# Projection stage: eight heads in the first pass and row tiles transposed on TensorE

**Trace summary.** The page is one execution under the profiler, slowest core; times in us unless marked ns, Lnnn a source line. Parts: engine busy times, 40 slices in busy tenths (PEclk is TensorE's granted clock), DMA queues, the critical chain, the costliest instruction groups (busy, mean ns, idle before and its releaser), DMA issues. The chain is left out here.

```text
span 3587.7 us, 38386 instructions; the slowest of 8 cores (3548.7 to 3587.7 us)
## 1 busy us (share of the span) xinstructions
PE 3211.2 (90%) x14464; PEld 1390.8 (39%) x14464; DVE 1013.5 (28%) x1651; ACT 909.7 (25%) x1060; POOL 157.1 (4%) x282
## 2 busy tenths in 40 slices
PE   2877799999999599999999664899999999999999
PEld 0322344444444233333333321344444444444444
DVE  1544332232232011111111222235445344320000
ACT  2344200000000266666666211111111111100000
POOL 0000010010000000000000000000000000000000
PEclk8988899999999799999999876999999999999999
DMA  9799964554433721112220123544444444445663
GB/s 209 200 215 214 216 167 148 144 155 151 127 118 131 185 64 40 41 43 54 53 53 1 71 88 110 101 77 76 77 76 78 75 78 75 79 86 126 121 126 82
DMA packets 177699, 388.40 MB, mean 108 GB/s; under 512 B 92512, under 2 KB 117088, under 8 KB 151920
## 3 DMA queue, kind: packets, MB, share of 16 engines
q0 software_dynamic: 49520, 172.02, 25.2%
q1 hardware_dynamic: 114688, 188.76, 20.0%
q10 hardware_dynamic: 13312, 25.17, 1.9%
HBM read 427.85 MB, written 75.50 MB: 140 GB/s over the span
## 5 line engine op out<-in xcount | busy, mean ns | idle before, releaser
L228 PE MATMUL psP<-wslot,xT 128*128 128x512 bf16 x2048 | 479.7, 394 | 149.4 <-DMA xT<-lnsb 149.4
L460 ACT ACTIVATE expT<-psS 128x1024 bf16<-128x1024 f32 x512 | 520.4, 1023 | 237.3 <-PE psS L425 237.3
L232 PE MATMUL psP<-xT,wslot 128*128 128x512 bf16 x2560 | 567.2, 381 | 11.7 <-ACT Vb L332 11.7
L681 PE MATMUL ps<-l,w 128*128 128x512 bf16 x2048 | 465.6, 381 | 33.0 <-DMA l<-s_ln2T 33.0
L688 PE MATMUL ps<-l,w 128*128 128x512 bf16 x2048 | 462.9, 379 | 0.0
L706 PE MATMUL ps<-w,hT 128*128 128x512 bf16 x2048 | 442.2, 379 | 0.0
L232 PEld LDWEIGHTS psP<-xT,wslot 128*128 128x128 bf16 x2560 | 251.6, 98 | 318.4 <-issue 20.6
L228 PEld LDWEIGHTS psP<-wslot,xT 128*128 128x128 bf16 x2048 | 205.2, 101 | 415.3 <-issue 193.2
L441 PE MATMUL psSum<-expT,ones 128*128 128x512 bf16 x1024 | 304.2, 378 | 48.7 <-ACT expT L460 43.3
L425 PE MATMUL psS<-Qp,Kp 128*128 128x512 bf16 x1024 | 300.8, 381 | 37.0 <-DMA Vp<-s_v 37.0
L681 PEld LDWEIGHTS ps<-l,w 128*128 128x128 bf16 x2048 | 200.8, 98 | 277.0 <-issue 37.3
(11 more groups left out here) (78 smaller groups left out, 1419.4 us busy)
## 6 DMA issues: line engine op xcount, KB each, us to landing
w<-wgu POOLq DMA_DIRECT2D x64, 1024.0 KB, 8.1
xT<-s_xT SPq DMA_DIRECT2D x24, 2048.0 KB, 8.5
xin<-x SPq DMA_DIRECT2D x32, 1024.0 KB, 7.1
w<-wdc POOLq DMA_DIRECT2D x32, 1024.0 KB, 8.2
s_xT<-xT POOLq DMA_DIRECT2D x8, 2048.0 KB, 16.7
s_v<-Vb ACTq DMA_DIRECT2D x32, 512.0 KB, 9.6
Kp<-s_k SPq DMA_DIRECT2D x32, 512.0 KB, 8.4
Vp<-s_v SPq DMA_DIRECT2D x8, 2048.0 KB, 15.3
```

The source lines that it names most:

```text
L228: m = t.matmul(psP[t_ % 8][:, :], X[:, q0:q0 + 128], W[:, hc * 512:(hc + 1) * 512], start=(hc == 0), stop=(hc == NHC - 1))
L232: m = t.matmul(psP[t_ % 8][:, :], W[:, c0:c0 + 128], X[:, hc * 512:(hc + 1) * 512], start=(hc == 0), stop=(hc == NHC - 1))
L460: a.activation(out=expT[n % 4][:, :], in_=psS[n % 2][:, :], func=AF.Exp, scale=float(ESC)).then_inc(exped, 1)
L681: m = t.matmul(ps[2 * (n % 4)][:, :], w[it % NW][:, hc * 128:(hc + 1) * 128], l2[:, hc * QR + r * 512:hc * QR + (r + 1) * 512], start=(hc ...
```

**Old kernel.**

| what | before |
|---|---|
| times of three runs, us | 3580.39, 3909.51 (the median), 4148.77 |
| the profiled execution's own time, us | 3589.3 |
| its span on the slowest core (core 3), us | 3587.7 |
| spans of the 8 cores, us | 3548.7 to 3587.7 |
| granted TensorE clock of the cores, share of full | 0.959 to 0.965 |
| TensorE matmul busy | 3211.2 us (90%) |
| VectorE busy | 1013.5 us (28%) |
| ScalarE busy | 909.7 us (25%) |
| HBM read / written | 427.85 / 75.50 MB |

**Computes.**

```python
def _layernorm(x, axis=-1, eps=1e-5):
    m = jnp.mean(x, axis=axis, keepdims=True)
    v = jnp.var(x, axis=axis, keepdims=True)
    return (x - m) / jnp.sqrt(v + eps)

def attn(x, wq, wk, wv, wo):              # x: (2, 4096, 2048), 16 heads of 128
    xq = _rope_apply((x @ wq.T).reshape(b, s, h, hd), cos, sin)
    xk = _rope_apply((x @ wk.T).reshape(b, s, h, hd), cos, sin)
    xv = (x @ wv.T).reshape(b, s, h, hd)
    scores = jnp.einsum('bqhd,bkhd->bhqk', xq, xk) / jnp.sqrt(hd)
    probs = jax.nn.softmax(scores, axis=-1)
    out = jnp.einsum('bhqk,bkhd->bqhd', probs, xv).reshape(b, s, d)
    return out @ wo.T

def ffn(x, w_gate, w_up, w_down):         # 2048 -> 8192 -> 2048
    h = jax.nn.silu(x @ w_gate) * (x @ w_up)
    return _sparsify_2to4(h) @ w_down     # of each 4 values the 2 largest magnitudes stay

x = x + attn(_layernorm(x), wq, wk, wv, wo)
x = x + ffn(_layernorm(x), w_gate, w_up, w_down)
```

**Patch.** The projection stage now has three passes: the first computes eight heads (groups 0 and 1) and the other two four heads each. The weights have six slots instead of four. The row tiles are transposed by TensorE against an identity matrix into two PSUM buffers of 128x1024 bfloat16, and VectorE copies them into `xT`; the projection keeps six PSUM buffers instead of eight. The tiles are ordered in groups of four (six with queries), one for each row tile of the first pass; the transposes of the row tile four ahead stand after the second tile of such a group, and the normalising runs five ahead. The position tables move to GpSimd's queue, and the store of `xT` to SyncE's. The identity is loaded at the start instead of in the attention stage. The three later stages are otherwise the same.

```diff
-    NG = H // 4
-    NX = 4
+    NX, NL = 4, 3
+    NP = 6
     xin = [sb(f"xin{i}", D, F32) for i in range(NX)]
-    ln = [sb(f"lnsb{i}", D) for i in range(3)]
+    ln = [sb(f"lnsb{i}", D) for i in range(NL)]
     xT = [sb(f"xT{i}", NHC * 512) for i in range(2)]
-    w = [sb(f"wslot{i}", NHC * 512) for i in range(4)]
+    w = [sb(f"wslot{i}", NHC * 512) for i in range(6)]
     cosF, sinF = ([sb(f"{n}{i}", 512, F32) for i in range(2)] for n in ("cosF", "sinF"))
     rc, rs, ic, is_ = (sb(n, 512, F32) for n in ("rcos", "rsin", "icos", "isin"))
...
-    psP = [sc.enter_context(nc.psum_tensor(f"psP{i}", [128, 512], F32)) for i in range(8)]
-    stat = const["stat"]
+    psP = [sc.enter_context(nc.psum_tensor(f"psP{i}", [128, 512], F32)) for i in range(NP)]
+    psT = [sc.enter_context(nc.psum_tensor(f"psTl{i}", [128, 1024], BF16)) for i in range(2)]
+    stat, ident = const["stat"], const["ident"]
 
     x_in = [sem(f"p1_x{i}") for i in range(NX)]
-    summed, squared, varied, rooted, biased, applied, own = (
-        sem(f"p1_{n}") for n in ("sum", "sq", "var", "std", "nb", "ln", "own"))
-    turned = [sem(f"p1_t{i}") for i in range(4)]
+    summed, squared, varied, rooted, biased, applied, own, turned, copied = (
...
-    def tiles_of(blk):
-        first = ["v0", "v1", "v2", "v3", "k0R", "k0I", "k1R", "k1I"]
-        later = ["k0R", "k0I", "v0", "v1", "k1R", "k1I", "v2", "v3"]
-        own_rows = ["q0R", "q0I", "q1R", "q1I"] if blk < 2 else []
-        return first, later, own_rows
-
-    tiles = []
-    for g in range(NG):
+    SLOT = {(0, "v"): 0, (0, "k"): 1, (1, "v"): 2, (1, "k"): 3, (0, "q"): 4, (1, "q"): 5,
+            (2, "k"): 4, (2, "v"): 5, (2, "q"): 0, (3, "k"): 1, (3, "v"): 2, (3, "q"): 3}
+    PASSES = ((0, 1), (2,), (3,))
+
+    quads = []
+    for ps_, groups in enumerate(PASSES):
         for blk in range(NBK):
-            first, later, own_rows = tiles_of(blk)
-            for kind in (first if g == 0 else later) + own_rows:
-                tiles.append((g, blk, kind))
+            if ps_ == 0 and blk == 0:
+                for kinds in (("v0", "v1", "v2", "v3"), ("k0R", "k0I", "k1R", "k1I")):
+                    for g in groups:
+                        quads.append((ps_, blk, [(g, k) for k in kinds]))
+                for g in groups:
+                    quads[2 + g][2].extend((g, k) for k in ("q0R", "q0I", "q1R", "q1I"))
+                continue
+            for g in groups:
+                for j in range(2):
+                    kinds = [f"k{j}R", f"k{j}I", f"v{2 * j}", f"v{2 * j + 1}"]
+                    if blk < 2:
+                        kinds += [f"q{j}R", f"q{j}I"]
+                    quads.append((ps_, blk, [(g, k) for k in kinds]))
+    tiles = [(ps_, blk, g, kind, qd) for qd, (ps_, blk, ts) in enumerate(quads) for g, kind in ts]
     NTL = len(tiles)
-    last_of_block, last_of_kind, first_of_kind = {}, {}, {}
-    for t_, (g, blk, kind) in enumerate(tiles):
-        last_of_block[g, blk] = t_
+    last_of_block, last_of_kind, first_of_kind, first_of_block = {}, {}, {}, {}
+    v_index, half_index, v_of_block = {}, {}, {}
+    for t_, (ps_, blk, g, kind, qd) in enumerate(tiles):
+        last_of_block[ps_, blk] = t_
+        first_of_block.setdefault((ps_, blk), t_)
         last_of_kind[g, kind[0]] = t_
         first_of_kind.setdefault((g, kind[0]), t_)
-    v_index, half_index = {}, {}
-    for t_, (g, blk, kind) in enumerate(tiles):
         if kind[0] == "v":
             v_index[t_] = len(v_index)
+            v_of_block.setdefault((g, blk), []).append(t_)
         else:
             half_index[t_] = len(half_index)
-    pairs = [t_ for t_ in range(NTL) if tiles[t_][2][-1] == "R"]
+    pairs = [t_ for t_ in range(NTL) if tiles[t_][3][-1] == "R"]
+    v_blocks = sorted(v_of_block, key=lambda gb: v_of_block[gb][3])
...
         @block.gpsimd
         def _(p):
-            load_weight(p, 0, "v")
-            load_weight(p, 0, "k")
-            load_weight(p, 0, "q")
-            load_weight(p, 1, "k")
-            pair = 0
-            for g in range(NG):
-                for blk in range(NBK):
-                    n = NBK * g + blk
-                    if g == 0:
-                        for t4 in range(4):
-                            p.wait_ge(turned[t4], 16 * (blk + 1))
-                        p.dma_start(out=d["s_xT"][blk], in_=xT[n % 2][:, :]).then_inc(xT_out[n % 2], 16)
-                    if g + 1 < NG and blk == 2:
-                        p.wait_ge(projected, last_of_kind[g, "q"] + 1)
-                        load_weight(p, g + 1, "v")
-                    while pair < len(pairs) and tiles[pairs[pair]][:2] == (g, blk):
-                        kind = tiles[pairs[pair]][2]
-                        p.wait_ge(roped, 2 * pair + 2)
-                        dst = d["s_k" if kind[0] == "k" else "s_q"][2 * g + int(kind[1])]
-                        for c in range(2):
-                            p.dma_start(out=dst[c, :, blk * 512:(blk + 1) * 512],
-                                        in_=KQ[pair % 2][c][:, :]).then_inc(kq_out[pair % 2], 16)
-                        pair += 1
-                if g + 1 < NG:
-                    p.wait_ge(projected, last_of_block[g, NBK - 1] + 1)
-                    load_weight(p, g + 1, "q")
-                    if g + 2 < NG:
-                        load_weight(p, g + 2, "k")
+            def load_tables(n):
+                ps_, blk = divmod(n, NBK)
+                if n >= 2:
+                    p.wait_ge(mults, 2 * rope_count(*divmod(n - 2, NBK)))
+                for tab, name in ((cosF, "cosT"), (sinF, "sinT")):
+                    p.dma_start(out=tab[n % 2][:, :],
+                                 in_=d[name][:, blk * 512:(blk + 1) * 512]).then_inc(tab_in[n % 2], 16)
+
+            for gk in ((0, "v"), (1, "v"), (0, "k")):
+                load_weight(p, *gk)
+            load_tables(0)
+            load_tables(1)
+            for gk in ((1, "k"), (0, "q"), (1, "q")):
+                load_weight(p, *gk)
+            for pair, t_ in enumerate(pairs):
+                ps_, blk, g, kind, qd = tiles[t_]
+                if t_ == first_of_block[0, 2]:
+                    for gk in ((2, "k"), (2, "v")):
+                        p.wait_ge(projected, last_of_kind[gk[0] - 2 if gk[1] == "k" else 1, "q"] + 1)
+                        load_weight(p, *gk)
+                if t_ == first_of_block[1, 0]:
+                    p.wait_ge(projected, last_of_block[0, NBK - 1] + 1)
+                    for gk in ((2, "q"), (3, "k"), (3, "v"), (3, "q")):
+                        load_weight(p, *gk)
+                p.wait_ge(roped, 2 * pair + 2)
+                dst = d["s_k" if kind[0] == "k" else "s_q"][2 * g + int(kind[1])]
+                for c in range(2):
+                    p.dma_start(out=dst[c, :, blk * 512:(blk + 1) * 512],
+                                in_=KQ[pair % 2][c][:, :]).then_inc(kq_out[pair % 2], 16)
+                n = NBK * ps_ + blk
+                if pair + 1 == rope_count(ps_, blk) and n + 2 < NBK * 3:
+                    load_tables(n + 2)
             for i in range(2):
                 p.wait_ge(kq_out[i], 32 * len(range(i, len(pairs), 2)))
 
...
                     sp.wait_ge(applied, i - NX + 1)
                 sp.dma_start(out=xin[i % NX][:, :], in_=d["x"][i * 128:(i + 1) * 128, :]).then_inc(x_in[i % NX], 16)
...
-            def load_tables(n):
-                blk = n % NBK
-                if n >= 2:
-                    sp.wait_ge(mults, 2 * len([t_ for t_ in pairs if t_ <= last_of_block[divmod(n - 2, NBK)]]))
-                for tab, name in ((cosF, "cosT"), (sinF, "sinT")):
-                    sp.dma_start(out=tab[n % 2][:, :],
-                                 in_=d[name][:, blk * 512:(blk + 1) * 512]).then_inc(tab_in[n % 2], 16)
-
-            for i in range(NX):
+            load_x(0)
+            sp.dma_start(out=ident[:, :], in_=d["ident"][:, :]).then_inc(const["id_in"], 16)
+            for i in range(1, NX):
                 load_x(i)
-            load_tables(0)
-            load_tables(1)
-            for i in range(NT):
-                blk, t4 = divmod(i, 4)
-                sp.wait_ge(applied, i + 1)
-                if blk >= 2 and t4 == 0:
-                    sp.wait_ge(projected, last_of_block[0, blk - 2] + 1)
-                    sp.wait_ge(xT_out[blk % 2], 16 * (blk // 2))
-                sp.dma_start_transpose(
-                    out=xT[blk % 2][:, :].rearrange("p (c q) -> p c q", q=512)[:, :, t4 * 128:(t4 + 1) * 128],
-                    in_=ln[i % 3][:, :]).then_inc(turned[t4], 16)
-                if i + NX < NT:
-                    load_x(i + NX)
-                if t4 == 3 and blk >= 2:
-                    load_tables(blk)
-            for n in range(NBK, NBK * NG):
-                blk = n % NBK
+            for i in range(NX, NT):
+                load_x(i)
+                blk, t4 = divmod(i - NX, 4)
+                if t4 == 3:
```

(198 more changed lines are left out.)

**Estimate beforehand.** The prediction took TensorE to fill the projection stage, with first-pass waits for transposed rows removed: 45 + 995 + 40 + 28 + 25 + 10 = 1143 us instead of 1191, so 3589 less 48 gives about 3540 us, range 3495 to 3585.

**Effect.** Run time went down by 1.0%.

The changed kernel took 3556.4 us (median of ten runs), the kernel before 3587.8 us; both medians hold runs in which the cores of a die showed a lower clock, and without those the changed kernel lies at 3540 to 3545 us in nearly all runs. Its time is 0.9895 of the time before, 95% interval 0.9871 to 0.9919. Of some 3583 us that is 38 us less, with 29 to 46 as the bounds.

A forecast was written before the change was run, and what follows sets the result against it.

The forecast's parts named there:

- before the first tile: Start of the projection stage: 45 us before the first tile, as in the kernel before (45.75 us).
- 288 tiles at 3.453 us: Projection stage on TensorE: 288 tiles of bare matmul at 3.45 us a tile, 995 us.
- TensorE transposes: 512 transposes added on TensorE in the projection stage: 1.3 us for a row tile, some 40 us in all.
- waits for weights in block 0: First pass, block 0: six weights wanted instead of three, the fifth landing near 120 us, about 28 us of stall.
- start of the second pass: Four weights go out ahead of key stores; queries want theirs after four tiles and stores hold VectorE: 25 us.
- block borders: Projection stage, at the borders of blocks: another 10 us.
- ScalarE and VectorE had been close to the limit: First pass: with two projection tiles per head group beside each row tile, both engines are no longer close to the limit.
- The way to a slower kernel: VectorE, blocked on key stores behind weights at both loads, holds normalising and copies: 60 us more, ending at 3600 us.

**Why the prediction held, and which of its terms were off.**

**The main cause.** The kernel got 38 us faster (ratio 0.9895, 0.9871 to 0.9919) because its first pass no longer waits for the supply of transposed rows: of 149.4 us of such waits on core 3, 1.6 us are left. With the transposing DMAs that supply took 11.2 us for 128 rows, with the DMA engines full (87.5% of their time by SyncE's queue and 23.6% by GpSimd's, from 250 to 430 us), while four heads have 6.9 us of matmul for them. The change cures this twice. Eight heads in the first pass give 13.8 us of matmul for each row tile; TensorE transposes take the work off the DMA, and the supply falls to 8.4 us or less. Each alone is enough: with eight heads and the DMA transposes kept, the kernel took 3532 to 3540 us; with four heads and TensorE transposes, once the query tiles stood last in their blocks again and the position tables no longer behind three weights, 3524 to 3527 us. The changed kernel with both takes 3541 (on the chip of the four-head run; the eight-head run was on another). So the gain isn't the sum of two parts, and beside eight heads the TensorE transposes cost 25 us of TensorE's time and save only a wait of 9.4 us.

**The gain that was given back.** The first two groups of heads are done 64 us earlier on a middle core (81.6 us on core 3), and 27 us are lost at the start of the second pass. 13.5 us are a wait for the queries' weight, wanted after four tiles instead of eight. 7.8 us are PSUM buffers that VectorE could not empty, because it waited up to 31.2 us for a key store that stood in GpSimd's queue behind four weight loads of 4.2 MB. Of the other 5.6 us, 5.1 are matmul at a lower granted clock after these two gaps: 64 matmuls took 16.8 and 16.3 us instead of 14.0, and the granted clock is the last but two of these columns (window, busy time of each engine, clock, DMA share, GB/s):

```profile
540.00:630.00 90.00, 85.97 (x411) 39.24 (x408) 23.89 (x38) 7.76 (x13) 10.98 (x17) 0.99 0.46 126
630.00:720.00 90.00, 72.73 (x313) 31.81 (x314) 23.87 (x38) 3.58 (x6) 9.80 (x17) 0.86 0.78 143
```

The prediction named both waits and took 25 us for them. With the three loads of the last pass issued later and the query tiles last in their blocks, both vanished, and the kernel took 3518 us beside 3541 for the changed kernel on the same chip.

**Term by term**, against a stage end forecast at 1143 us and measured at 1136 us on core 3:

| term | forecast, us | measured, us |
|---|---|---|
| before the first tile | 45 | 55.9 |
| 288 tiles at 3.453 us | 995 | 995 |
| TensorE transposes | 40 | 25 (28 row tiles at 0.89; the first four lie in the idle start) |
| waits for weights in block 0 | 28 | 25.3 (23.9 + 1.5) |
| start of the second pass | 25 | 21.3 (13.5 + 7.8) |
| block borders | 10 | 2.6 |
| slow clock after gaps | none | 10 (32, 96, 64 and 64 matmuls in 9.8, 23.2, 16.8 and 16.3 us, at full clock 7.1, 20.9, 14.0 and 14.0) |

The measured terms add up to 1135 us. Some terms were too small (21 us for the start and the clock) and others too large (29 us for the transposes, the borders and the weights), so that the stage end was met within 7 us is partly luck.

- The 45 us before the first tile were copied from the kernel before, where they ended with a transposed row. With that gone, the first value weight ends them, at 55.9 us: the rows were transposed by 36 us and TensorE then waited 20.4 us. What failed is the step that kept the old start time although what had set it was removed. The first 90 us move 234 GB/s with the DMA engines at a share of 1.04, so work taken off them there is only replaced.
- The transposes were priced at 1.3 us a row tile, from a stretch partly at a low clock where 128 of them were busy for 16.2 us, and all 32 row tiles were counted. In a gapless stretch 16 take 0.89 us, or 56 ns each, and the first four row tiles are transposed while TensorE has nothing else to do.
- A slow clock after gaps was left out. After the 23.9 us gap 96 matmuls took 23.2 us, and at full clock they take 20.9.
- The gain was forecast as 48 us and is 38, or 41 if the profiled execution of 3568 us is left out. The forecast took all that the stage gains as gained by the kernel, since the stages behind are unchanged. On core 3 the stage ended 55 us earlier, but the span is only 42 us shorter: the attention stage begins after a wait of 42.7 us for its stored values instead of 37.0, and what follows took 2366.8 us instead of 2359.8 (2358 to 2364 us on the other cores of both kernels). The forecast also started from the slowest core of one execution. Its stage ended at 1191 us, a middle core's at 1173, with shorter waits for rows (134.0 us on core 0 against 149.4), and the change takes away just these waits.
- The step that was wrong in its reason: the forecast said that ScalarE and VectorE had been close to the limit in the first pass. With TensorE transposes at four heads both do the same work for each row tile, VectorE the copies besides, and a row tile takes 8.4 us, of which TensorE works 7.8; what had taken 11.2 us were the transposing DMAs. The sum was not touched by it, but a reader would take from it that only a longer pass relieves the two engines, and it does not say that one half of the change is enough.
- The way to a slower kernel, 60 us more from VectorE blocked on stores at both groups of loads, happened at a small size: after the two weight loads at block 2 of the first pass VectorE waited 12.3 us for a key store and TensorE then 2.6 us on copies, after those of the second pass 7.8.

The Trainium skill, "VectorE: DVE Perf Modes", section "The three transpose paths", gives 390 ns for a 128x128 transpose on TensorE against 1309 ns by the DMA, and its section "Rules for kernel authors" says to use TensorE where PSUM will do as the destination. The order of the two agrees here, though both came out lower in batches of 16 (56 ns at the pace of the queue against 11.2 us for 16 blocks, or 700 ns each, beside other transfers). The rule brought nothing in this kernel's first pass with eight heads: there the DMA's transposes hide behind 13.8 us of matmul, while TensorE's cost it 25 us, and with eight heads and the DMA transposes kept the stage ended 15 us earlier.

The Trainium skill, "DMA: Bandwidth & Descriptors", section "Issuing engines are not separate DMA queues", says that transfers issued by different engines run on the same 16 DMA engines and interleave. The trace agrees: in the first pass of the kernel before, SyncE's queue (87.5%) and GpSimd's (23.6%) together fill them from 250 to 430 us.

**What stays open.** Why the first value weight lands only at 55.9 us, while the later ones follow 17 to 19 us apart, is not shown. Ten row tiles of input, 1 MB each, are asked for in the same time, and two more weights stand right behind it. With four heads it landed at 54 to 60 us on the eight cores with two more weights right behind it, and at 51 to 55 us with the position tables there instead, on another chip, so the loads behind it may be a part of the reason. GpSimd issued the fourth weight only at 55.9 us. The 7.8 us that spreading the loads removed is seen in the trace and not in the time. Four heads with the DMA transposes and the new order of tiles were not run, so what that order does by itself is not measured; with the DMA engines full in the kernel before, it could hardly have sped up the rows.

**What to carry to other kernels.**

When a producer and a consumer are out of balance, look at whether the change makes the producer faster or gives the consumer more work for each piece; if one of them is enough, the other is paid for and brings nothing. After a change of the order of work, look at the first wait for each input that is loaded late: here a tile moved from ninth to fifth place in its block cost 11 to 16 us in each pass whose weight was loaded at its start. A small store on a queue that also carries large loads can wait for all of them (here one landed after 47.2 us instead of 2.9), so large loads that are not urgent are better issued later, one at a time; alone that did not show in the time here, together with the old place of the query tiles it did.

**What the runs showed of the hardware that was not expected.**

Sixteen 128x128 transposes fit into 0.89 us of TensorE's queue, although each is recorded as busy for 219 ns. VectorE copied 128x1024 bfloat16 values out of PSUM in 685 ns, the time that it takes to multiply 128x512 float32 values there with a table (688 ns), which are half as many values and the same bytes. A transposing DMA of 128x2048 values landed after 4.4 us at best and 12.8 us in the median beside other transfers, and after 4.8 us in the median in the run with eight heads and the DMA transposes kept (180 to 430 us), so its price lay in the company it kept.
